# Weight transfers tied to TensorE's progress, a later table gather, and a constant tile at the start

### What is the reference?

```python
x = x + xattn(_layernorm(x), ctx, ctx, pos, mask, Wq, Wk, Wv, Wo)   # x, ctx: (32, 64, 512) f32
x = x + ffn(_layernorm(x), w_gate, w_up, w_down)

def xattn(query, key, value, pos, mask, ...):       # 32 heads of 128, 8 key/value heads
    q, k, v = query @ Wq, key @ Wk, value @ Wv
    q = q * cos[pos] + rotate_half(q) * sin[pos]    # same for k
    scores = where(mask == 0, -1e9, q @ k.T / sqrt(128))
    return (softmax(scores) @ v) @ Wo

def ffn(x, ...):                                    # octonion products of ternary weights
    Wq = scale * clip(round(W / scale), -1, 1)      # scale = mean(abs(W))
    M = einsum('jik,jod->koid', S_OCT, Wq)          # gate, up, down
    return down(silu(gate(x)) * up(x))
```

### What was edited?

SyncE now waits, before most weight transfers, until TensorE has finished a given stage (`k_done`, `q_done`), and the order of the transfers changes. GpSimd issues the gather of the rotation rows only once the last value weights of the first half are in. TensorE multiplies a constant tile 12 times before the values. The sums, ternary steps and expansions of the FFN weights move two to three pairs later.

```diff
@@ -45,10 +45,11 @@
 TAIL = PAIRS - 2
 O_BUFS = 4
 GU_RING, EARLY, BACK = 3, 2, 3
-FFN_SUM_SLOTS, FFN_MEAN_SLOT = (2, 2, 3), 4
-FFN_TERN_SLOT, BELOW_SLOTS, BELOW_ON_DVE = 5, (4, 5, 6, 7), (4,)
+FFN_SUM_SLOTS, FFN_MEAN_SLOT = (4, 5, 6), 7
+FFN_TERN_SLOT, BELOW_SLOTS, BELOW_ON_DVE = 8, (7, 8, 9, 10), (4,)
+WARM_UP = 12
 EXPAND = [(w, kt, k) for w in range(2) for kt in range(KT) for k in range(OCT)]
-EXPANDS_IN = {7: 5, 8: 8, 9: 8, 10: 8, 11: 8, 12: 8, 13: 8, 14: 11}
+EXPANDS_IN = {9: 8, 10: 11, 11: 11, 12: 11, 13: 11, 14: 12}
 _TRIPLES = [(1, 2, 3), (1, 4, 5), (1, 7, 6), (2, 4, 6), (2, 5, 7), (3, 4, 7), (3, 6, 5)]
@@ -250,17 +251,26 @@
             for k in range(KT):
                 load_v(1, k)
             for g in range(KV_HEADS):
+                if g >= 4:
+                    sp.wait_ge(v_done, 2)
                 sp.dma_start(wk[:, g, :, :], wqkv[g][:, :, 0:HEAD_DIM]).then_inc(wk_in[g], 16)
+            sp.dma_start(mask_raw[:, :, :], mask).then_inc(mask_in, 16)
+            sp.wait_ge(k_done, 1)
             load_q(0)
-            sp.dma_start(mask_raw[:, :, :], mask).then_inc(mask_in, 16)
+            sp.wait_ge(k_done, 7)
             load_q(1)
+            sp.wait_ge(q_done, 2)
             load_o(0)
+            sp.wait_ge(q_done, 3)
+            load_q(2)
             for w in range(2):
+                sp.wait_ge(q_done, 4 + w)
                 sp.dma_start(gu_raw[w], w_gu[w]).then_inc(gu_in[w], 16)
+            load_o(1)
+            sp.wait_ge(q_done, 6)
             sp.dma_start(down_raw[:, :], w_down).then_inc(down_in, 16)
             sp.dma_start(signs[:, :], signs_in).then_inc(signs_in_sem, 16)
-            load_q(2)
-            load_o(1)
             load_o(2)
             for g in range(WQ_BUFS, KV_HEADS):
                 load_q(g)
@@ -320,6 +330,7 @@
             pool.affine_select(out=ident[:, :], in_=ident[:, :], compare_op=ALU.not_equal, fill=1.0,
                                base=0, pattern=[[-1, P]], channel_multiplier=1).then_inc(ident_ready, 1)
             pool.wait_ge(pos_ready, 1)
+            pool.wait_ge(wv_in[0][KT - 1], 16)
             for i in range(TILES):
                 pool.indirect_dma_start(rope_rows[:, i, :], None, rope_table,
                                         bass.IndirectOffsetOnAxis(pos_row[:, i:i + 1], 0)).then_inc(rope_in, 16)
@@ -666,6 +677,10 @@
                     ins = pe.transpose(turn[i][:, k, :], normed[:, i, k * P:(k + 1) * P], ident[:, :])
                 ins.then_inc(x_turned, 1)
+            pe.wait_ge(consts_ready, 1)
+            for i in range(WARM_UP):
+                pe.matmul(ps[:, 0, 0:P], ones[:, :], ones[:, :], start=True, stop=True)
             values(0)
             pe.wait_ge(ident_ready, 1)
             pe.wait_ge(rope_in, 16 * TILES)
```

### What does the profiler show before the change?

How to read it: one execution, slowest core, us unless ns; L and a number is a source line. 1 busy time by engine, 2 the same in 40 slices (tenths; PEclk the granted TensorE clock), 3 DMA queues, 4 the chain that set the end, 5 groups by cost and what they waited for, 6 DMA issues and landing times.

```text
span 224.4 us, 2943 instructions; the slowest of 8 cores (220.8 to 224.4 us)
## 1 busy us (share of the span) xinstructions
PE 210.8 (94%) x1042; PEld 146.1 (65%) x1042; DVE 83.4 (37%) x176; ACT 59.7 (27%) x208; POOL 88.7 (40%) x135
## 2 busy tenths in 40 slices
PE   0989999999999999999999999999999994999993
PEld 0434788888867667577586676675763443987771
DVE  1012066565742434464454524413422145212112
ACT  2005300002474332142131221321424311542230
POOL 4000025223441216536497376375478920033220
PEclk9999898888999999999999999999999998599999
DMA  4989999997000091083074068121400000000002
GB/s 83 265 255 231 266 293 316 307 349 268 9 3 1 6 314 57 0 279 95 3 256 119 0 204 236 37 57 53 184 25 0 0 0 3 0 0 3 0 0 93
DMA packets 17502, 26.21 MB, mean 117 GB/s; under 512 B 1680, under 2 KB 11408, under 8 KB 16464
## 3 DMA queue, kind: packets, MB, share of 16 engines
q1 hardware_dynamic: 17392, 25.77, 37.9%
q0 software_dynamic: 96, 0.26, 0.4%
HBM read 24.24 MB, written 0.52 MB: 110 GB/s over the span
## 4 chain that ended last, share of the span: by engine, by line
PE 89%; DMA 4%; DVE 2%; SPq 2%; ACT 1%; issue 1%; DVEq 0%; ACTq 0%
PE ps L656 26%; PE ps L611 26%; PE ps L724 9%; PE ps L598 7%; PE ps L625 6%; PE ps L647 5%; DMA wq<-in_wqkv 4%; PE ps L592 4%; PE ps L734 4%; PE ps L635 1%; PE ps L666 1%; SPq L247 1%; SPq L242 1%; ACT o_all L381 1%; DVE by_sin L581 0%
## 5 line engine op out<-in xcount | busy, mean ns | idle before, releaser
L611 PE MATMUL ps<-x_t,wq 128*128 128x256 f32 x256 | 60.2, 391 | 0.0
L656 PE MATMUL ps<-wo,o_all 128*128 128x512 f32 x128 | 59.0, 604 | 0.9 <-ACT o_all L381 0.9
L611 PEld LDWEIGHTS ps<-x_t,wq 128*128 128x128 f32 x256 | 49.2, 197 | 6.6
L656 PEld LDWEIGHTS ps<-wo,o_all 128*128 128x128 f32 x128 | 23.0, 190 | 25.7 <-issue 24.3
L290 POOL TENSOR_TENSOR q_rot<-by_cos,by_sin 128x512 f32<-128x512 f32 x16 | 20.2, 1263 | 38.2 <-DVE by_sin L441 38.2
L441 DVE SCALAR_TENSOR_TENSOR by_sin<-ps,sin_t 64x512 f32<-64x512 f32 (+1 forms) x48 | 28.8, 600 | 0.6
L374 ACT ACTIVATE probs<-ps,neg_max 128x64 f32<-128x64 f32 x64 | 19.2, 314 | 33.5 <-DVE neg_max L467 33.5
L301 POOL TENSOR_SCALAR m_gu<-tern,signs 128x176 f16<-128x176 f16 x64 | 25.8, 425 | 0.0
L438 DVE SCALAR_TENSOR_TENSOR by_cos<-ps,cos_t 128x512 f32<-128x512 f32 (+1 forms) x24 | 14.4, 602 | 28.7 <-PE ps L611 15.2
L592 PE MATMUL ps<-wq,c_t 128*128 128x512 f32 x32 | 17.5, 705 | 6.3 <-DMA wq<-in_wqkv 6.3
L625 PEld LDWEIGHTS ps<-k_rot,q_rot 128*128 128x128 f32 x128 | 16.9, 195 | 6.0 <-issue 3.1
(11 more groups left out here) (85 smaller groups left out, 184.2 us busy)
## 6 DMA issues: line engine op xcount, KB each, us to landing
wq<-in_wqkv SPq DMA_DIRECT2D x8, 1024.0 KB, 9.1
wo<-in_wo SPq DMA_DIRECT2D x8, 1024.0 KB, 5.5
wq<-in_wqkv SPq DMA_DIRECT2D x8, 256.0 KB, 8.3
m_gu<-in_wqkv SPq DMA_DIRECT2D x8, 256.0 KB, 6.0
h_hi<-in_w_gu SPq DMA_DIRECT2D x1, 704.0 KB, 16.9
h_lo<-in_w_gu SPq DMA_DIRECT2D x1, 704.0 KB, 18.3
perm<-tern_d SPq DMA_DIRECT2D x32, 22.0 KB, 1.9
c_t<-in_ctx_t SPq DMA_DIRECT2D x4, 128.0 KB, 5.7
```

Of the source, the lines that this page charges most:

```text
L611: ins = pe.matmul(q_ps[n % 2][:, j, :], wq[g % WQ_BUFS][:, k, c], x_t[:, k, :], start=(k == 0), stop=(k == KT - 1))
L656: ins = pe.matmul(y_ps[i], o_all[n % O_BUFS][:, i, h, :], wo_sb[g % WO_BUFS][:, 2 * u + h, :], start=(n == h == 0), stop=(n == LAST and h ...
```

### How fast was the old version?

| | |
|---|---|
| time, median of 3 runs | 225.82 us (225.52 to 228.14) |
| the profiled execution: time, span | 226.22 us, 224.4 us |
| spans of the 8 cores | 220.8 to 224.4 us |
| busy share PE, DVE, ACT, POOL | 94%, 37%, 27%, 40% |
| granted TensorE clock, slowest core: 14.4 to 36 us, 36 to 42, 42 to 60, 60 to 183 | 0.94 to 0.98, 0.81, 0.86, 1.00 |
| what moved over DMA from 5.5 to 42 us | 220 to 315 GB/s |
| issue to landing: wq 1 MB, wo 1 MB (medians) | 9.1 us, 5.5 us (wo at least 4.9) |
| issue to landing: gather of the rotation rows | 7.2 and 9.3 us |
| issue of one permutation transfer, least and median | 0.51, 0.59 us |
| landing of the last first-half value weights | 14.32 us |

### What did the forecast say?

TensorE was taken to bound the kernel, busy 94% of the span. The sum was 225.8 + 4.5 + 5 + 6 of waits + 1 of clock - 1 - 1.5 = 239.8 us; predicted 240 us, range 232 to 246.

### What happened to the run time?

Change in run time: +12.6%.

The changed kernel takes 254.99 us (median of 4 runs, 254.18 to 256.15) against 226.35 us for the kernel before (4 runs, 225.52 to 228.14): 1.126 times as long, 95% interval 1.117 to 1.134, or 28.6 us slower. Ratios here leave out executions in which the cores of a die ran at a lower clock than the rest, or which took over 1.5% longer than the fastest of the same kernel, and where that leaves few it is said.

A forecast was written before the change was run, and what follows sets the result against it.

The forecast's parts named there:

- Where it would wait: On TensorE, which works in order: three added waits in series, for rotation rows, group 3's query weights and the last wo.
- Gather: Between the value halves: rotation rows, gathered from about 14 us, land at about 21 us; TensorE stands 4.5 us.
- Query weights of pairs 6 and 7: Group 3's wq, queued behind down weights, signs and a wo from 72.7 us, lands near 83, needed at 78.0: 5 us.
- Last output weights: Last wo, behind 42 permutation transfers on SyncE, issued at 176 to 179 us, landing 5 us later: 6 us, 4 to 8.
- The clock behind the waits: On TensorE after the three waits: some clock may be lost, 1 us.
- Gain from calmer transfers: From 36 to 60 us, where the clock was 0.81 to 0.86: a higher clock gains 1.5 us.
- The earlier end of the first value half: At the first value weights: less contention for them gains 1 us.
- The constant tile: Before the values on TensorE: gains nothing by itself, since the first value weights land only at 14.3 us whatever the clock.
- The way in which it would not be slower: Transfers land much faster on empty queues and calmer transfers give back 4 us of clock: about 225 us; same 0.04, faster 0.03.

### Why was the prediction wrong?

The prediction said 240 us, range 232 to 246; 255 us were measured, on the side forecast and outside the range. The main cause of the measured outcome: three transfers, of a table and of two weights, now land after TensorE needs them, and TensorE, which takes its work in order, stands 6.3, 9.2 and 7.8 us for them and then works on at half clock for some microseconds. With those three transfers put back, and all the rest of the change kept, the kernel took 1.005 times the time of the kernel before (interval 1.001 to 1.008) in place of 1.126. The prediction had these waits; what failed is the size of its terms, above all 1 us for the clock behind all three waits, where 8.2 us were lost, and 5 us for the second wait, where the slowest core stood 9.2.

- **Where it would wait: right.** The three waits named were the gather of the rotation rows, the query weights of pairs 6 and 7, and the last output weights. In the trace after, they are the three longest of TensorE, and no other passes 1.8 us.
- **Gather: right in time, short in the sum.** TensorE was to go on at about 21 us, and went on at 21.46, where the kernel before did at 16.41: 5.1 us. The prediction had 4.5 us, and then took 1 us off because the first value half would end earlier. That half did end 1.2 us earlier, but the landing of the gather decides when TensorE goes on, so this only lengthened its wait, to 6.3 us.
- **Query weights of pairs 6 and 7: the wait was mis-sized.** The prediction had 5 us, from the pace of 2 MB in 9.5 us seen in the kernel before. By that pace the 2,420 KB (2.5 MB) issued up to these weights take 11.2 us, 5.9 us of waiting. The eight cores waited 5.6 to 9.2 us, and the slowest core 9.2. The step that failed takes one pace for all cores: up to the landing they moved 231 to 306 GB/s, the three with the longest waits 231 to 242. It also takes only the bytes issued before: of two weights issued 3 us later, 0.3 to 1.0 MB moved ahead of the last part, on cores with long and with short waits. With these two held back, two cores waited 5.6 and 6.1 us, where the same two of the changed kernel waited 5.8 and 9.2. Why some cores were slower stays open: in three of four neighbouring pairs the later issuer was the slow one, and no run separates a neighbour's transfers from a core's own. The Trainium skill, DMA: Bandwidth & Descriptors, section "Queues, rings and completion order", says that a transfer is spread over several engines, each going through its own ring in order, and that completion need not come in the order of issue. The trace agrees that later bytes can move first, 3.5 MB on the slowest core where 2.5 MB were issued up to the weights. A completion out of order is not seen here: these weights landed at 94.3 us and the next ones at 96.8.
- **Last output weights: right in mechanism, low in size.** The prediction had their issue at 176 to 179 us and 5 us to land, and called that 6 us of waiting, 4 to 8; beside the need at 175.44 us its own terms give 5.6 to 8.6. It was 27.08 us of small transfers of the down weights ahead of them in SyncE's queue, 5.1 us to land and 7.8 us of waiting.
- **The clock behind the waits: the term that missed most.** The prediction put 1 us for all three and gave no reason for the size. The second value half took 9.34 us against 7.30 before, pair 6's queries 6.05 against 3.46, the last projections and head outputs 12.6 against 9.7: 2.0, 2.6 and 3.0 us, and 0.6 us more in the rotation transposes (1.08 us against 0.44), 8.2 in all. With TensorE multiplying a constant tile inside the same waits, the three long stretches took 7.0, 3.7 and 9.8 us at a granted clock of 1.00, and the kernel 1.105 times the time before. The Trainium skill, TensorE: Matmul & The Clock Gate, Part 1, has two states of that clock that follow how busy TensorE has lately been, the lower one for an idle engine; the trace agrees with 0.50 from within the wait to 4.2 us behind it.
- **Gain from calmer transfers: smaller than forecast.** The prediction had 1.5 us from a higher clock between 36 and 60 us. Between the two slowest cores the stretch from the first keys to the scores of pair 4 shortened by 0.6 us, and by 0.2 us between the medians of the eight cores. From 44 to 48 us the clock stood at 0.81 with 9 GB/s of transfers beside TensorE, as it had with 346 in the kernel before, so the low clock did not go when the transfers did; what sets it stays open. On the chip where the three transfers were put back the kernel before was hardly at a low clock (0.98 to 1.00 over the span), so that run says nothing of this gain.
- **The earlier end of the first value half: open.** It ended at 15.2 us against 16.4 on the two slowest cores. With the gather back at its start, on another chip, it ended between about 15.0 and 16.7 us over the eight cores, and with the gather late on that same chip between 14.3 and 16.3, so less contention from the gather is not shown to be the reason.
- **The constant tile: right that it brings nothing by itself.** TensorE multiplies it until 6.3 us, and then the first value half waits for weights again (1.1 us), and the kernel with only the three transfers put back was not faster than the kernel before.

The sum forecast was 4.5 + 5 + 6 of waiting, 1 of clock, less 2.5: 14 us. On the slowest cores of the two traces it is 5.1 + 9.2 + 7.8 of later going on, 8.2 of clock behind it, less 0.6: 29.7 us of the 29.8 between the spans. Of the 15.8 us missing, the clock is 7.2, the second wait 4.2, the last one 1.8, the gather with the 1 us taken off it 1.6, and the gain from the clock that did not come 0.9. The way in which it would not be slower, transfers landing in far less time on empty queues, did not come about: the gather landed in 4.9 and 5.9 us where 7.2 and 9.3 had been measured, and still missed.

### What carries over to other kernels?

When a transfer is tied to an engine's progress, the time from the trigger to the need must cover all bytes issued at that trigger, at the pace of the core that fares worst and not of a median one. Look also at what stands behind many small issues in one in-order queue: 42 of them held a 1 MB weight back by 27 us. And a wait of 6 us or more on TensorE costs more than itself, here 2 to 3 us of half clock behind each.

### What did the runs show of the hardware?

- The granted TensorE clock fell to 0.50 within waits of 6.3, 9.2 and 7.8 us and stayed there for at least 3.5, 4.2 and 3.9 us of work behind them. Matmuls on a constant tile inside the waits kept it at 1.00, in the second one while the DMA moved 315 GB/s beside them.
- The granted clock was 0.81 from 44 to 48 us, TensorE busy throughout, with 346 GB/s of transfers in one kernel and 9 GB/s in the other.
- 1 MB behind 1.4 MB took 9.5 to 13.2 us to land, over eight cores that issued it within 3.3 us of each other; in three of four neighbouring pairs of cores the later issuer took about 3 to 3.5 us longer. Up to that landing 2.8 to 3.5 MB had moved on each core, of which 2.5 MB were issued up to it.
- The 42 small transfers took SyncE 27.0 to 27.8 us to issue in every trace read, 0.65 us each.
